# Moving the numerator of seven channel tiles in eight from VectorE to ScalarE and GpSimd in a recurrence stage, with one more token tile measured on VectorE

## Chip, cores and metric

One core of one Trainium2 chip. The metric is the device time of one execution in microseconds (us); less is better. Engines: TensorE (PE in the rows, PEld for its weight loads), VectorE (DVE), ScalarE (ACT), GpSimd (POOL), and SyncE (SP), which only issues transfers here.

## What is computed

Input x has 8 batches of 512 tokens and 1024 channels. Each batch goes through a layernorm, a recurrence over its tokens for each channel, and a quantised two-layer network:

```python
k = _layernorm(x);  v = ctx_2048                       # (8, 512, 1024)
# per batch and channel, over the tokens t; w = -exp(time_decay), u = time_first
y_t = (aa + e^(u+k_t) * v_t) / (bb + e^(u+k_t))        # (written with a running maximum in the reference)
aa, bb = e^w * aa + e^k_t * v_t,  e^w * bb + e^k_t
x = x + tanh(g_xattn) * y
h = gelu(quant_linear(_layernorm(x), w1, b1))          # int8 values, one scale over the whole tensor; 4096 columns
x = x + tanh(g_ffn) * quant_linear(h, w2, b2)
```

## The kernel before

The program is written engine by engine, each engine's instructions in the order in which they run; semaphores (`wait_ge`, `then_inc`) join the engines, and nothing reorders the work afterwards. It has three stages: the recurrence (to about 325 us), the first linear layer with its gelu (to about 800 us; a ramp that takes the first 512 columns of each batch, and then groups of 1024 tokens), and the second linear layer (16 blocks of 256 tokens, each of seven products).

**The recurrence.** For each of 8 batches the kernel goes through 8 channel tiles of 128 channels (tile s of batch b; tile number n = 8b + s). `exp_k` on ACT makes e^k (`EK`, half a batch of channels at a time), `ekv` on POOL (L577) multiplies it into v. TensorE transposes both (`kv_transpose`, L1431), so that channels lie on the partitions and the 512 tokens along the row, into two PSUM banks for the numerator and the denominator; two such pairs of banks alternate. VectorE's `scan` (L938) copies the first column of both (L945), runs two scans of 511 elements (L947), and forms numerator and denominator together, state + e^u times the PSUM value, in one operation of 128x1024 (L952) into `ND`, of which there are two. ACT's `reciprocal` (L748) makes 1/denominator by Ln and Exp; POOL's `divide` (L584) multiplies; TensorE's `y_product` (L1443) transposes back onto x; and every second tile ACT's `y_out` (L729) copies the sum x + y out of PSUM with row sums.

Between tiles the engines do other things. VectorE measures two of the next batch's four token tiles for the layernorm (`x_bn`, L966) and ACT the other two (`x_sums`, `x_squares`, L694 and L704); POOL makes the coefficients from them (`x_coefs`, L558, eight small operations). For the batch before, VectorE makes the mean of the new rows (`x2_mean`, L955), ACT squares (`x2_square`, L738), and VectorE takes maxima (`x2_largest`, L1004). In the last batch POOL also rounds four weight tiles (`round_weights`, L549).

**The joints.** After the last batch TensorE transposes the rounded weights, VectorE evicts them (`evict_w1a`, L1000), and TensorE runs `WARM_X` = 30 products whose results aren't used (L1521) while the other engines find the quantisation scale. Then come the first products in two halves (`first_half`, L1494). At the start of the second layer VectorE makes the sums and differences of operands of block 0 (`first_forms`, L1367) and rounds those of block 1 (`round_h`, L1280); ACT scales parts of h (`scale_h`, L887) and copies two results (`copy_e5`, `copy_u2`, L900 and L905), the second of which TensorE waits for before it goes on.

## Time and profile before

| | us |
|---|---|
| three executions, median (lowest to highest) | 1203.16 (1201.75 to 1206.14) |
| the profiled execution, its own time | 1203.02 |
| its span, first to last instruction | 1201.2 |
| TensorE busy | 1085.3 (90%) |
| VectorE busy | 931.5 (78%) |
| ScalarE busy | 628.2 (52%) |
| GpSimd busy | 402.3 (33%) |

The busy shares are means over stages with different limits, so the profile is read by stage, on the engines' rows in order of time. Times in rows count from the start of the span; 1.8 us of the execution lie outside it. A row's duration is that of the operation from its start to its end; the next operation on the engine often starts a little before that end, so the step from one start to the next is read as well. "Granted clock" is the share of its full speed that TensorE was given.

### The profile page before, as it was taken

How to read it: one execution, taken by the hardware profiler on the slowest of the kernel's cores; microseconds unless marked ns; L12 is line 12 of the kernel's file. 1: busy time of each engine (PE TensorE's matmuls, PEld its weight loads, DVE VectorE, ACT ScalarE, POOL GpSimd, SP SyncE). 2: the span in 40 equal slices, each digit the busy share in tenths (PEclk: the TensorE clock that was granted, in tenths of full speed). 3: DMA queues.
4: the chain of work that ended last, by engine and by line, in shares of the span. 5: the costliest groups of instructions: out<-in, count | busy, mean ns of one | idle time of the engine just before them, and what ended most of it. 6: DMA issues, size and time to landing. Idle time of an engine off the chain costs nothing.

```text
span 1201.2 us, 18223 instructions
## 1 busy us (share of the span) xinstructions
PE 1085.3 (90%) x5415; PEld 594.4 (49%) x5415; DVE 931.5 (78%) x1189; ACT 628.2 (52%) x944; POOL 402.3 (33%) x357
## 2 busy tenths in 40 slices
PE   3777777766779999999999999998999999999998
PEld 2766666656555444444444444433444444444443
DVE  6999999999878667564646464898888788878883
ACT  5788888886678433333333333354454445444530
POOL 2655556554401232423222332601321122112311
PEclk9888888998789999999999999999999999999999
DMA  7343535433118999898899889995877777777752
GB/s 280 141 166 116 210 144 205 169 121 131 70 44 225 282 302 336 257 287 236 278 261 279 274 248 288 276 305 199 291 243 249 257 284 248 258 249 283 254 192 105
DMA packets 196099, 271.54 MB, mean 226 GB/s; under 512 B 82992, under 2 KB 148576, under 8 KB 194272
## 3 DMA queue, kind: packets, MB, share of 16 engines
q1 hardware_dynamic: 196064, 271.12, 68.5%
q8 instruction: 16, 0.26, 0.1%
q14 instruction: 19, 0.16, 0.0%
HBM read 151.54 MB, written 100.66 MB: 210 GB/s over the span
## 4 chain that ended last, share of the span: by engine, by line
PE 69%; DVE 11%; issue 9%; ACT 5%; POOL 3%; DMA 2%; SPq 1%; ACTq 0%; DVEq 0%; POOLq 0%
PE psum L1542 28%; PE psum L1573 27%; DVE arena L947 4%; PE psum L1586 4%; PE psum L1492 4%; DVE arena L952 3%; PE psum L1418 2%; PE psum L1441 1%; DMA arena<-arena 1%; ACT arena L751 1%; ACT arena L744 1%; POOL arena L587 1%; POOL arena L582 1%; PE psum L1501 1%; PE psum L1445 1%
## 5 line engine op out<-in xcount | busy, mean ns | idle before, releaser
L1542 PE MATMUL psum<-arena 128*128 128x512 bf16 x1776 | 383.6, 379 | 0.0
L1573 PE MATMUL psum<-arena 128*128 128x512 f16 x1520 | 332.5, 380 | 4.6 <-ACT arena L908 4.6
L1542 PEld LDWEIGHTS psum<-arena 128*128 128x128 bf16 x1776 | 173.8, 98 | 209.3
L870 ACT ACTIVATE arena<-psum,cols,sc 128x1024 f32<-128x1024 f32 x111 | 133.7, 1204 | 252.3 <-PE psum L1542 246.5
L1573 PEld LDWEIGHTS psum<-arena 128*128 128x128 f16 x1520 | 149.0, 98 | 185.5 <-ACT arena L908 5.1
L1204 DVE TENSOR_REDUCE hmax<-arena 128x1024 f32 (+1 forms) x111 | 134.5, 1218 | 135.8 <-ACT arena L870 135.4
L891 ACT ACTIVATE arena<-arena,one 128x1024 f32<-128x1024 f32 x125 | 152.7, 1237 | 85.5 <-DMA arena<-h_spill 82.9
L676 POOL TENSOR_TENSOR arena<-arena 128x1024 f32<-128x1024 f32 x32 | 83.7, 2624 | 301.4 <-DMA arena<-x_spill 280.5
L947 DVE TENSOR_TENSOR_SCAN arena<-dec,psum 128x511 f32<-128x511 f32 x128 | 148.3, 1200 | 0.3 <-issue 0.3
L1286 DVE TENSOR_SCALAR arena<-arena 128x1024 f16<-128x1024 f32 x128 | 115.8, 909 | 41.7 <-ACT arena L891 41.6
L1418 PE MATMUL psum<-identf,arena 128*128 128x128 f32 x505 | 82.1, 316 | 48.6 <-DVE arena L952 27.7
L587 POOL TENSOR_TENSOR arena<-arena 128x512 f32<-128x512 f32 x64 | 81.4, 1272 | 113.1 <-ACT arena L752 112.4
L1445 PE MATMUL psum<-arena 128*128 128x128 f32 x512 | 77.5, 298 | 42.6 <-POOL arena L587 42.3
L1445 PEld LDWEIGHTS psum<-arena 128*128 128x128 f32 x512 | 69.7, 206 | 54.5 <-POOL arena L587 52.8
L1418 PEld LDWEIGHTS psum<-identf,arena 128*128 128x128 f32 x505 | 67.9, 163 | 55.1 <-DVE arena L952 40.3
L550 POOL TENSOR_SCALAR arena<-arena,iw 128x1024 f32<-128x1024 f32 x32 | 35.9, 1122 | 173.5 <-DVE sc L1135 173.5
L952 DVE SCALAR_TENSOR_TENSOR arena<-psum,eu,arena 128x1024 f32<-128x1024 f32 x64 | 82.2, 1284 | 3.3 <-PE psum L1445 0.7
L582 POOL TENSOR_TENSOR arena<-arena 128x512 f32<-128x512 f32 x60 | 75.2, 1276 | 17.9 <-ACT arena L726 17.9
L1441 PE MATMUL psum<-arena,identf 128*128 (+1 forms) x256 | 78.3, 461 | 0.0
L751 ACT ACTIVATE arena<-arena,lsc 128x512 f32<-128x512 f32 x64 | 46.3, 723 | 53.1 <-DVE arena L952 52.4
L552 POOL TENSOR_SCALAR arena<-arena 128x1024 f16<-128x1024 f32 (+1 forms) x64 | 68.7, 1073 | 12.5 <-POOL arena L550 12.5
L898 ACT ACTIVATE psum<-psum 128x512 f32<-128x512 f32 x16 | 9.3, 582 | 109.0 <-PE psum L1586 109.0
(150 smaller groups left out, 1184.2 us busy)
## 6 DMA issues: line engine op xcount, KB each, us to landing
arena<-h_spill SPq DMA_DIRECT2D x128, 512.0 KB, 4.5
h_spill<-arena SPq DMA_DIRECT2D x112, 512.0 KB, 4.4
arena<-in_L_ffn_w_dram SPq DMA_DIRECT2D x36, 512.0 KB, 4.8
arena<-in_ctx_dram SPq DMA_DIRECT2D x16, 1024.0 KB, 11.2
x_spill<-arena SPq DMA_DIRECT2D x8, 2048.0 KB, 6.6
arena<-x_spill SPq DMA_DIRECT2D x32, 512.0 KB, 5.5
out_dram<-arena SPq DMA_DIRECT2D x32, 512.0 KB, 2.8
arena<-in_x_dram SPq DMA_DIRECT2D x7, 2048.0 KB, 8.0
```

The lines of the kernel that those rows point to most:

```text
L587: nc.gpsimd.tensor_tensor(nd[:, 0, :], nd[:, 0, :], nd[:, 1, :], ALU.mult).then_inc(y_ready, 1)
L870: nc.scalar.activation(HST[slot].rearrange("p (a s) -> p a s", a=2), psum[:, 2 * (slot % 2):2 * (slot % 2) + 2, :], ACT.Gelu, scale=sc1[:, ...
L891: nc.scalar.activation(h_part(B, q8), h_part(B, q8), ACT.Identity, scale=ish, bias=magic_c).then_inc(hn_ready, 1)
L947: nc.vector.tensor_tensor_scan(out=STATE[:, a, 1:T], data0=dec[:, s:s + 1].to_broadcast([P, T - 1]), data1=kv[:, a, 0:T - 1], initial=0.0, ...
L952: nc.vector.scalar_tensor_tensor(out=ND[s % 2], in0=kv, scalar=eu[:, s:s + 1], in1=STATE[:, :, 0:T], op0=ALU.mult, op1=ALU.add).then_inc(n ...
L1204: nc.vector.tensor_reduce(hmax[:, bass.ds(RAMP_GELU + g, 1)], HST[slot], axis=AX, op=ALU.max, apply_absolute_value=True).then_inc(h_max, 1)
L1286: nc.vector.tensor_scalar(dst.rearrange("p t i s -> p i t s"), h_part(B, q8).rearrange("p i (t s) -> p i t s", t=2), -MAGIC, None, ALU.add ...
L1418: last = nc.tensor.transpose(dst(i), src(i), ident)
L1441: nc.tensor.matmul(y_at(t, p), identf[:, :], x_at(b)[:, t, p * PW:(p + 1) * PW], start=(t % 2 == 0), stop=False, skip_group_check=True)
L1445: last = nc.tensor.matmul(y_at(t, p)[:, at:at + P], ND[s % 2][:, 0, t * P:(t + 1) * P], TGI, start=False, stop=True, skip_group_check=True)
L1542: last = nc.tensor.matmul(bank(2 * (slot % 2) + h), W1S[jj][:, c, :], xqT(2 * tg_ + h)[:, c, :], start=(c == 0), stop=(c == NC - 1))
L1573: last = nc.tensor.matmul(bank(k), lhs[:, i, :], rhs[:, i, :], start=(i == 0 and not onto), stop=(i == KH - 1), skip_group_check=onto)
```

## The change

Seven of the eight channel tiles (`BY_POOL`, all but s = 4) get their numerator in another way. ACT scales the numerator's PSUM bank by e^u into one buffer `NUM` (`scale_num`), ahead of the reciprocal of the tile before; POOL adds the state to it (`add_state`) ahead of the tile's `divide`. VectorE still runs both scans, the denominator's first, and waits for ACT's scaling before it touches the numerator's bank; its last operation then covers the denominator alone, 128x512. The state has two buffers for the numerator's half. The other parts: VectorE measures three of the next batch's token tiles and ACT one; `x2_mean` goes to POOL and ACT in tile 3; one of the maxima moves from tile 5 to tile 6; `WARM_X` is 44; after the last batch TensorE transposes three weight tiles before the last `y_product`, VectorE evicts three before `x2_mean`, and all four transposes of the first token tiles come before `first_half`; in the second layer's block 0 ACT does `copy_u2` right after `copy_e5`, and VectorE does four `round_h` of block 1 inside `first_forms`.

```diff
-        STATE = words(12288, 2 * T).rearrange("p (a s) -> p a s", a=2)
+        STATE = [words(at, n).rearrange("p (a s) -> p a s", a=2)[:, :, 0:T] for at, n in ((12800, 1024), (12288, 2048))]
+        NUM = words(15872, T)
-        DVE_TILES, ACT_TILES = range(2), range(2, NT)
+        DVE_TILES, ACT_TILES = range(3), range(3, NT)
+        BY_POOL = (0, 1, 2, 3, 5, 6, 7)
+        def split_before(n_batch, s):
+            return len(BY_POOL) * n_batch + sum(k < s for k in BY_POOL)
-        X2_MAX = {4: (0,), 5: (1,), 7: (2, 3)}
+        X2_MAX = {4: (0,), 6: (1,), 7: (2, 3)}
-        WARM_X = 30
+        WARM_X = 44
...
+                def add_state(b, s):
+                    pool.wait_ge(scans, 3 * (NC * b + s) + 3)
+                    pool.wait_ge(num_act, split_before(b, s) + 1)
+                    ge(pool, y_T, NC * b + s - 1)
+                    nc.gpsimd.tensor_tensor(ND[s % 2][:, 0, :], NUM, STATE[s % 2][:, 0, :], ALU.add
+                                            ).then_inc(num_pool, 1)
+                def x2_mean(b):
+                    pool.wait_ge(x2_ready, X2_PER * (b + 1))
+                    link(nc.gpsimd.tensor_tensor(acc[:, :, 0:2], acc[:, :, 0:2], acc[:, :, 2:4], ALU.add))
+                    nc.gpsimd.tensor_tensor(x2s[:, :], acc[:, :, 0], acc[:, :, 1], ALU.add).then_inc(sum_ready, 1)
...
                     for s in range(NC):
+                        if s in BY_POOL:
+                            add_state(b, s)
                         if s < 2:
                             ekv(b, gen, par, 1, (2 * s, 2 * s + 1))
+                        if s == 3 and not first:
+                            x2_mean(b - 1)
                         if s == 3 and not last:
                             x_coefs(b + 1, 1 - par)
...
+                def scale_num(b, s):
+                    n = NC * b + s
+                    act.wait_ge(kv_T, n + 1)
+                    ge(act, num_pool, split_before(b, s))
+                    nc.scalar.activation(NUM, bank(2 * (s % 2)), ACT.Identity, scale=eu[:, s:s + 1]
+                                         ).then_inc(num_act, 1)
                 def batch(b, gen_next, par, first, last):
                     for s in range(NC):
+                        if s < NC - 1:
+                            if s + 1 in BY_POOL:
+                                scale_num(b, s + 1)
+                        elif not last and 0 in BY_POOL:
+                            scale_num(b + 1, 0)
                         reciprocal(NC * b + s, s)
...
+                        if s == 3 and not first:
+                            x2_mean(b - 1)
...
                     copy_e5(B)
+                    if first:
+                        copy_u2(B)
                     if more:
                         scale_h(B + 1, (4, 5))
-                    copy_u2(B)
+                    if not first:
+                        copy_u2(B)
...
+                    if s in BY_POOL:
+                        nc.vector.tensor_copy(state[:, 1, 0:1], kv[:, 1, 0:1])
+                        scan_one(state, kv, s, 1)
+                        dve.wait_ge(num_act, split_before(b, s) + 1)
+                        nc.vector.tensor_copy(state[:, 0, 0:1], kv[:, 0, 0:1]).then_inc(scans, 1)
+                        scan_one(state, kv, s, 0)
...
-                        if s == 2 and not first:
-                            x2_mean(b - 1)
...
                 evict_w1a(0)
                 evict_w1a(1)
+                evict_w1a(2)
                 x2_mean(LAST)
-                evict_w1a(2)
                 evict_w1a(3)
...
                     dve.wait_ge(hs_ready, 4)
+                    for q8 in range(4):
+                        round_h(1, q8, 1)
...
-                y_product(LAST, NC * NB - 1, NC - 1)
                 pe.wait_ge(nd_ready, NC * NB)
                 for i in range(G0):
+                    if i == G0 - 1:
+                        y_product(LAST, NC * NB - 1, NC - 1)
                     pe.wait_ge(w1a_b, i + 1)
...
-                for t in range(3):
+                for t in range(NT):
                     xq_transpose(0, t)
                 first_half(0)
-                xq_transpose(0, 3)
```

Where the new instructions stand is shown at three places. All large buffers are parts of one tensor, `arena`, so rows are told apart by their lines and by the semaphores that they wait for.

GpSimd, tiles 0 to 3 of the first batch, before (L582 is `ekv`, L587 `divide`; the last row stands for two divisions):

```order
L582 TENSOR_TENSOR arena<-arena 128x512 [waits ek_ready,v_ld1]
L582 TENSOR_TENSOR arena<-arena 128x512 [waits ek_ready]
L587 TENSOR_TENSOR arena<-arena 128x512 [waits recip]
L582 TENSOR_TENSOR arena<-arena 128x512 [waits ek_ready,v_ld1]
L582 TENSOR_TENSOR arena<-arena 128x512 [waits ek_ready]
L587 TENSOR_TENSOR arena<-arena 128x512 [waits recip] x2
```

GpSimd, tiles 1 and 2 in the changed kernel (L590 is `add_state`, L603 `ekv`, L610 `divide`):

```order
L590 TENSOR_TENSOR arena<-arena 128x512 [waits num_act,scans]
L603 TENSOR_TENSOR arena<-arena 128x512 [waits ek_ready,v_ld1]
L603 TENSOR_TENSOR arena<-arena 128x512 [waits ek_ready]
L610 TENSOR_TENSOR arena<-arena 128x512 [waits num_pool,recip]
L590 TENSOR_TENSOR arena<-arena 128x512 [waits y_T,num_act,scans]
L610 TENSOR_TENSOR arena<-arena 128x512 [waits num_pool,recip]
```

An addition now stands ahead of each division, and the multiplications of `ekv`, where there are any, stand between the two.

ScalarE, tiles 1 and 2 of the first batch, changed kernel: L793 is `scale_num`, L785 and L786 the Ln and Exp of `reciprocal`, L738 `x_squares`.

```order
L793 ACTIVATE arena<-psum,eu 128x512 [waits num_pool,kv_T]
L785 ACTIVATE arena<-arena,lsc 128x512 [waits nd_ready]
L786 ACTIVATE arena<-arena,lbi 128x512 [waits act_own]
L738 ACTIVATE arena,bnm<-arena,m 128x1024 [waits act_stat]
L793 ACTIVATE arena<-psum,eu 128x512 [waits num_pool,kv_T]
L785 ACTIVATE arena<-arena,lsc 128x512 [waits nd_ready]
```

Before, the Ln stood here without L793 in front; now each Ln, except those of tile 3 and of the last tile of all, stands behind a scaling for the next tile, which waits for POOL's addition (num_pool).

ScalarE in block 0 of the second layer, before: L891 is `scale_h`, L903 `copy_e5`, L908 `copy_u2`.

```order
L903 ACTIVATE arena<-psum 128x512 [waits mm2]
L891 ACTIVATE arena<-arena,one 128x1024 [waits hf_ld0]
L891 ACTIVATE arena<-arena,one 128x1024 [waits hf_ld1]
L908 ACTIVATE arena<-psum 128x512 [waits mm2]
L891 ACTIVATE arena<-arena,one 128x1024 [waits hf_ld2]
```

In the changed kernel the L908 row stands directly behind the L903 row, ahead of the two that wait for loads.

## Rows read from the trace of the kernel before

**Rows 1.** Busy time by engine, clock: first batch, a steady one (stretch first).

```profile
19.74:52.65 32.91, 24.05 (x138) 21.46 (x137) 31.85 (x39) 22.77 (x49) 20.37 (x23) 0.92 0.33 118
...
100.62:137.88 37.26, 28.01 (x160) 24.57 (x160) 36.37 (x46) 32.25 (x75) 21.61 (x24) 0.86 0.46 170
```

**Rows 2.** VectorE in order of time (start, length), tile 4 of that batch.

```profile
108.55 0.16 DVE L945 COPY arena<-psum 128x2 f32<-128x2 f32 x1
108.62 2.32 DVE L947 TENSOR_TENSOR_SCAN arena<-dec,psum 128x511 f32<-128x511 f32 x2
110.97 1.28 DVE L952 SCALAR_TENSOR_TENSOR arena<-psum,eu,arena 128x1024 f32<-128x1024 f32 x1
112.17 1.21 DVE L1006 TENSOR_REDUCE mx<-arena 128x1024 f32 x1
```

**Rows 3.** VectorE in order of time, one token tile measured.

```profile
131.44 1.27 DVE L970 BATCH_NORM_STATS2 bns<-arena 128x6 f32 x2
```

**Rows 4.** GpSimd in order of time, tiles 3 to 5 of that batch.

```profile
107.82 0.19 POOL L566 TENSOR_SCALAR bnm<-m 128x2 f32<-128x2 f32 x1 [0.62 <-ACT rstd L718]
...
110.65 1.26 POOL L587 TENSOR_TENSOR arena<-arena 128x512 f32<-128x512 f32 x1
113.98 1.28 POOL L587 TENSOR_TENSOR arena<-arena 128x512 f32<-128x512 f32 x1 [2.07 <-ACT arena L752]
115.21 2.52 POOL L582 TENSOR_TENSOR arena<-arena 128x512 f32<-128x512 f32 x2
```

**Rows 5.** ScalarE in order of time, tiles 3 and 4 of that batch.

```profile
109.86 1.13 ACT L744 ACTIVATE arena<-arena,nm 128x1024 f32 x1
...
110.99 0.36 ACT L735 ACTIVATE arena<-psum 128x256 f32 x1
...
112.42 0.73 ACT L751 ACTIVATE arena<-arena,lsc 128x512 f32<-128x512 f32 x1
```

**Rows 6.** ScalarE, two lines: count, length min/median/max in ns.

```profile
L833 ACT ACTIVATE arena<-psum,cols,sc x32: 763/777/780, 348.6 to 407.0; 128x512 f32 x20, 128x512 f32<-128x512 f32 x12
...
L898 ACT ACTIVATE psum<-psum x16: 582/582/582, 806.0 to 1175.9; 128x512 f32<-128x512 f32 x16
```

**Rows 7.** End of the recurrence in order of time: POOL, PE, ACT, DVE, ACT.

```profile
315.71 1.12 POOL L550 TENSOR_SCALAR arena<-arena,iw 128x1024 f32<-128x1024 f32 x1
...
318.28 1.27 POOL L587 TENSOR_TENSOR arena<-arena 128x512 f32<-128x512 f32 x1 [0.20 <-ACT arena L752]
...
319.60 2.08 PE L1445 MATMUL psum<-arena 128*128 128x128 f32 x8 [2.60 <-POOL arena L587]
...
321.83 0.38 ACT L735 ACTIVATE arena<-psum 128x256 f32<-128x256 f32 x1 [2.17 <-PE psum L1445]
...
324.03 0.16 DVE L959 TENSOR_REDUCE x2s<-acc 128x4 f32<-128x16 f32 x1
...
324.49 1.12 ACT L812 ACTIVATE psum<-arena,nm 128x1024 f32<-128x1024 f32 x1 [1.09 <-DVE nm L960]
```

**Rows 8.** TensorE in order of time, warm-up and first products.

```profile
325.64 6.65 PE L1521 MATMUL psum<-arena 128*128 128x512 bf16 x30 [1.20 <-DVE arena L1002]
...
338.95 6.17 PE L1501 MATMUL psum<-arena 128*128 128x256 bf16 x32
...
347.40 3.66 PE L1501 MATMUL psum<-arena 128*128 128x256 bf16 x32
```

**Rows 9.** Busy time by engine, then clock, first of these halves.

```profile
338.00:345.00 7.00, 6.88 (x41) 5.29 (x42) 3.87 (x8) 5.69 (x6) 1.37 (x2) 0.57 0.00 0
```

**Rows 10.** Second layer, block 0, in order of time: PE, ACT, DVE.

```profile
810.12 7.07 PE L1573 MATMUL psum<-arena 128*128 128x512 f16 x32
821.76 12.22 PE L1573 MATMUL psum<-arena 128*128 128x512 f16 x48 [4.58 <-ACT arena L908]
...
818.69 2.53 ACT L891 ACTIVATE arena<-arena,one 128x1024 f32<-128x1024 f32 x2 [4.33 <-DMA arena<-h_spill]
...
827.11 0.70 DVE L1347 TENSOR_TENSOR psum<-psum,arena 128x512 f32<-128x512 f32 x1
```

More of the change, by code:

```diff
@@ L937, in _, with scan_one, scan @@
                 own = Lagged(dve, dve_own)
-                def scan(n, s):
-                    kv = psum[:, 2 * (s % 2):2 * (s % 2) + 2, :]
+                def scan_one(state, kv, s, a):
+                    nc.vector.tensor_tensor_scan(out=state[:, a, 1:T], data0=dec[:, s:s + 1].to_broadcast([P, T - 1]),
+                                                 data1=kv[:, a, 0:T - 1], initial=0.0, op0=ALU.mult, op1=ALU.add
+                                                 ).then_inc(scans, 1)
+                def scan(b, n, s):
+                    kv, state = psum[:, 2 * (s % 2):2 * (s % 2) + 2, :], STATE[s % 2]
@@ L943, in scan @@
                     dve.wait_ge(kv_T, n + 1)
                     ge(dve, nd_ready, n)
-                    nc.vector.tensor_copy(STATE[:, :, 0:1], kv[:, :, 0:1]).then_inc(scans, 1)
-                    for a in range(2):
-                        nc.vector.tensor_tensor_scan(out=STATE[:, a, 1:T], data0=dec[:, s:s + 1].to_broadcast([P, T - 1]),
-                                                     data1=kv[:, a, 0:T - 1], initial=0.0, op0=ALU.mult, op1=ALU.add
-                                                     ).then_inc(scans, 1)
@@ L950, in scan @@
-                    dve.wait_ge(scans, 3 * n + 3)
+                    if s - 2 in BY_POOL:
+                        dve.wait_ge(num_pool, split_before(b, s - 2) + 1)
+                    elif s < 2 and s + NC - 2 in BY_POOL:
+                        ge(dve, num_pool, split_before(b - 1, s + NC - 2) + 1)
+                    if s in BY_POOL:
+                        nc.vector.tensor_copy(state[:, 1, 0:1], kv[:, 1, 0:1])
[3 more added lines that the diff above has]
+                        scan_one(state, kv, s, 0)
+                    else:
+                        nc.vector.tensor_copy(state[:, :, 0:1], kv[:, :, 0:1]).then_inc(scans, 1)
+                        for a in range(2):
+                            scan_one(state, kv, s, a)
@@ L951, in scan @@
+                    part = slice(1 if s in BY_POOL else 0, 2)
+                    dve.wait_ge(scans, 3 * n + (2 if s in BY_POOL else 3))
                     ge(dve, y_T, n - 1)
-                    nc.vector.scalar_tensor_tensor(out=ND[s % 2], in0=kv, scalar=eu[:, s:s + 1],
-                                                   in1=STATE[:, :, 0:T], op0=ALU.mult, op1=ALU.add
+                    nc.vector.scalar_tensor_tensor(out=ND[s % 2][:, part, :], in0=kv[:, part, :], scalar=eu[:, s:s + 1],
+                                                   in1=state[:, part, :], op0=ALU.mult, op1=ALU.add
@@ L1011, in batch @@
                         n = NC * b + s
-                        scan(n, s)
+                        scan(b, n, s)
                         if s in DVE_TILES and not last:
@@ L1061, in _ @@
                 with dve.Fori(0, (NB - 2) // 2) as it:
-                    own.enter(2 * (X_LINKS + 1), it)
+                    own.enter(2 * X_LINKS, it)
                     batch(2 * it + 1, it + 1, 1, False, False)
@@ L1328, in block_dve @@
                         by_scale(2, 0)
-                    if more:
+                    if more and not first:
                         round_h(B + 1, 0, nx)
@@ L1334, in block_dve @@
                         for q8 in (1, 2, 3):
-                            round_h(B + 1, q8, nx)
+                            if not first:
+                                round_h(B + 1, q8, nx)
                         form_s13(B + 1, nx, 0)
```

45 lines of the change are left out of this document (26 added, 19 removed).

## The prediction

> **What bounds the kernel now.** I read the busy time by engine in stretches first, then each engine's instructions in order of time at the places that the change touches. In the recurrence VectorE sets the pace: it is busy for 36.37 of the 37.26 us of a steady batch and for 31.85 of the 32.91 us of the first, while TensorE, ScalarE and GpSimd have 28.01, 32.25 and 21.61 us of work in 37.26 [rows 1]. Behind the recurrence comes a chain through all engines (last division, product, copy out, mean, squares) until the first linear layer starts [rows 7, 8], and after that TensorE is busy nearly always, so what counts there are its few gaps: one is the 4.58 us in block 0 of the second layer [rows 10].
>
> **What VectorE gains.** A tile takes it 0.07 us from copy to scans, 2.35 for the scans and 1.20 from the combining operation to the next, 3.62 in all [rows 2]. A split tile has two copies (0.14), two scan steps (half of 2.32 each, 2.3 together) and a combining operation of half the width. For that I take 0.67, between 0.60 (half of 1.20) and 1.20; it is nearest to half, because the work goes by elements and only a fixed part of some 0.14 remains. That is 3.1, so 0.51 less; over seven tiles 3.6. The third token tile adds 1.27 [rows 3], the mean of two small steps leaves (0.35). VectorE alone would need 37.26 - 3.6 + 1.27 - 0.35 = 34.6 us a batch.
>
> **What the others are given.** POOL gets seven additions, each the size of a division (a step of 1.23 from 113.98 to 115.21) [rows 4], so its work rises from 21.61 to 21.61 + 7 x 1.24 + 0.7 = 31.0. ScalarE loses one token tile's sum and square (about 2.2) and gets seven scalings. Their length is not in the trace: a plain copy of that shape takes 0.58, a gelu with a column each for scale and bias 0.78 [rows 6]. The scaling has one column, so I take the middle, 0.68, and a step of 0.60; 0.50 and 0.70 are the ends. The Trainium skill (ScalarE: Activation LUTs, section What ACT_TABLE_LOAD costs) gives 186 ns plus 0.833 ns an element plus 93 ns for each column operand; my estimate from it is 0.71, which would add about 0.7 us to the whole sum below.
>
> **The loop that this closes.** The work fits on each engine, but not the order. There is one buffer `NUM`, so the scaling of tile s+1 waits for the addition of tile s. On ScalarE the reciprocal of tile s stands behind that scaling. On POOL the division of tile s waits for that reciprocal, and the addition of tile s+1 stands behind the division. So from one addition to the next everything is in series:
> - Plain tiles (2 and 7): addition 1.27, handover 0.05 (POOL's end at 319.55 to TensorE's start at 319.60 [rows 7]), scaling 0.60, Ln, Exp and handover 1.56 (112.42 [rows 5] to 113.98 [rows 4]), division 1.24: 4.72.
> - Tiles with `ekv` (0, 1, 5, 6): POOL has four such steps in a row, 4 x 1.24 = 4.96; ScalarE's part is hidden beside them.
> - Tiles 3 and 4 together (4 has no addition): addition 1.24, the mean's two small steps on POOL 0.70 (the eight of the coefficients take 2.83 from 107.82 to 110.65 [rows 4]), the mean on ScalarE with its handover 0.35, then what stands there in order: square 1.13, copy out 1.43 [rows 5], scaling 0.60, reciprocal of tile 4 and handover 1.56, division 1.24: 8.25. POOL's own work (the coefficients too) is shorter, 7.25.
>
> A steady batch takes 4 x 4.96 + 2 x 4.72 + 8.25 = **37.5 us against 37.26**: VectorE's 34.6 are under it, and VectorE will wait for the scaling instead. Six such batches: +1.6. The first batch has no squares; there tiles 3 and 4 take 7.0 (reciprocal of tile 3 done 2.2 after its addition starts, then 1.43, 0.60, 1.56 and 1.24), so 36.3 against 32.91: +3.4. In the last batch POOL rounds weights too, 2.57 a piece (315.71 to 318.28 [rows 7]), and these stand in the loop behind the divisions of tiles 4, 5 and 6: two tiles with `ekv` 9.92, tile 2 4.72, tiles 3 and 4 8.25 + 2.57, tiles 5 and 6 2 x (4.72 + 2.57), last addition and division 2.51, 42.6 in all. From the first addition, 2.8 us after the copy at 19.74, the last division ends at 22.5 + 36.3 + 225.2 + 42.6 = 326.6, where it ended at 319.55: **+7.0 us**.
>
> **The joints.** The mean of the last batch waited behind two evictions until 324.03, though the copy out was done some 0.6 earlier; it now stands ahead of one of them: **-0.6**. The first half of the first products took 6.17 us where the second, of the same work, took 3.66 [rows 8]: the granted clock was 0.57 around it [rows 9], which is the lower level of 1.2 GHz most of the time, after TensorE had been idle from 332.3, the end of the warm-up. With 44 products and a warm-up that starts later (it waits for the fourth weight tile, as late as the divisions), it lasts until about when the first transposes can start, so I expect the upper level: -2.5. That the fourth transpose no longer stands behind the first half gives another 0.6: **-3.1**, or -0.6 if the clock falls all the same. In block 0 TensorE stops at 817.19 and goes on at 821.76, when ScalarE has copied a result, behind two scalings that waited 4.33 for a transfer [rows 10]. The copy now comes first: TensorE can go on 3.9 earlier, and its three products need not take 12.22 where 10.6 is their time at full clock (48 of 7.07/32). But the third of them waits for VectorE's sum at 827.11 [rows 10], and before it began at about 830.5. If that sum is as late as before, 2.7 is gained; if it comes 1.9 earlier, as ScalarE's next scaling would allow, 4.6. I take **-3.5**. The removed clearing of the state and the moved identity lie where VectorE waits for x anyway; if that cover were gone, the clearing would gain 1 us.
>
> **Sum.** +7.0 - 0.6 - 3.1 - 3.5 = -0.2 on the profiled execution's 1203.02 (span 1201.2 and 1.8 outside), so 1202.8; the median of the three executions shown is 0.14 above the profiled one: **1203.0 us**, no change that can be told: 0.5%, 6 us, is about what a measurement of this kernel can tell from none.
>
> **Rivals.**
> *VectorE still sets the pace.* For it: state and `ND` have two buffers each, and the scaling is wanted only after the first scan. A batch would take 34.6 (six times -2.7), the first 30.6, the last about 3.5 less: -22 in place of +7.0, and 1174. Against it: the loop is closed by the order on three engines, every piece of it but the scaling stands in the rows, and no piece can run ahead. Chance 0.05. A milder case, with scalings of 0.58, POOL steps of 1.22 and the joints at their best, gives 37.5 - 0.6 a batch and 1197; with what I have overlooked in that direction, faster by over 6 us has 0.12 more.
> *The handovers are dearer (slower than before).* I took 0.05 to 0.08 where the loop passes between POOL and ScalarE. ScalarE's copy out started 0.15 after TensorE's end (321.68 to 321.83 [rows 7]). At that price the plain tiles cost 0.2 more each and tiles 3 and 4, with four handovers, 0.4: 0.8 a batch, 6.4 in eight, 1209.4. From 0.15 a handover on this is slower by more than 0.5%; if the clock also falls in the first products, from 0.12. For it: in the loops many waits have register values and instructions of their own ahead of the operation. Against it: a division started 0.08 after ScalarE's Exp ended, and some of the waits added here can be taken while POOL still works on the operation before. Chance 0.22.
> *The clock falls in the warm-up's wake:* +2.5, 1205.5, inside the forecast's bounds.
>
> **Numbers.** Forecast within 0.5%: 0.61; faster 0.17 (0.05 + 0.12); slower 0.22. The range 1197 to 1210.5 reaches to both neighbours' nearer ends; outside it remain VectorE's pace with a little of the milder case, and handovers above 0.16.
>
> **What would show it.** In the changed trace a steady batch should last 37.2 to 38 us, POOL's rows should follow each other as addition, (two multiplications), division with hardly a gap in tiles 0, 1, 5 and 6 and about 2.1 of waiting for ScalarE's Exp in 2 and 7, and VectorE should show idle time ended by ScalarE's scaling. The last division should end near 326, the first half of the first products take 3.7, and the gap in block 0 fall under 1 us, with a new one before its last product. A batch near 34.6 with VectorE full would overthrow the loop; gaps over 0.15 at the handovers would bear out the slower rival.

## The result, and the profile after

The change is slower: a median of 1207.65 us (19 executions, 1204.63 to 1211.22) against 1202.46 (19, 1201.31 to 1206.14); the ratio is 1.0040, 95% interval 1.0030 to 1.0049, which is +4.8 us (+3.6 to +5.9). The forecast was 1203.0 and no change. The time lies in its range and within 0.5%, but the point is 4.7 us low, and the loss is a real one. The profiled execution of the change is the shortest of its 19: 1204.63, span 1202.8. So the profile shows +1.6 where the median shows +5; both need an answer.

How far the profiled execution of the change lies behind that of before, at five places (start times in the two traces):

| place | before | change | behind by |
|---|---|---|---|
| last division ends (L587, now L610) | 319.55 | 325.22 | +5.7 |
| first product of the ramp (L1492, now L1560) | 352.89 | 354.45 | +1.6 |
| block 0 of the second layer starts (L1586, now L1653) | 801.54 | 802.65 | +1.1 |
| block 1 starts | 833.82 | 832.76 | -1.1 |
| block 2 starts | 857.99 | 859.68 | +1.7 |

From block 2 on both take 24.17 a block. The recurrence lost 5.7 of the 7.0 that were forecast, the joints gave back 4.1 where 3.7 were forecast, and block 0 gained 2.2, which block 1 took away again with 0.6 more.

Busy time by engine in two stretches of the change, the first batch and a steady one, from one first addition to the next (columns as in [rows 1]):

```profile
22.12:58.24 36.12, 27.49 (x150) 24.70 (x151) 29.89 (x49) 26.63 (x53) 30.03 (x32) 0.86 0.30 109
95.72:133.28 37.56, 26.46 (x162) 23.60 (x160) 33.81 (x53) 34.17 (x79) 30.41 (x34) 0.86 0.45 170
```

A steady batch takes 37.56 where 37.26 stood [rows 1], and VectorE is now busy for only 33.81 of it: it lost 2.56 us of work, and the batch did not get shorter. GpSimd in order of time, tiles 2 to 5 (L590 addition, L610 division, L595 and L596 the mean's two steps):

```profile
105.55 1.28 POOL L590 TENSOR_TENSOR arena<-arena 128x512 f32<-128x512 f32 x1
108.99 1.27 POOL L610 TENSOR_TENSOR arena<-arena 128x512 f32<-128x512 f32 x1 [2.16 <-ACT arena L786]
110.22 1.26 POOL L590 TENSOR_TENSOR arena<-arena 128x512 f32<-128x512 f32 x1
111.45 0.20 POOL L595 TENSOR_TENSOR acc<-acc 128x8 f32<-128x8 f32 x1
...
114.87 1.26 POOL L610 TENSOR_TENSOR arena<-arena 128x512 f32<-128x512 f32 x1
117.52 1.29 POOL L610 TENSOR_TENSOR arena<-arena 128x512 f32<-128x512 f32 x1 [1.38 <-ACT arena L786]
118.75 1.28 POOL L590 TENSOR_TENSOR arena<-arena 128x512 f32<-128x512 f32 x1
```

This is the loop: from one addition to the next 4.67 in tile 2 (4.72 forecast) and 8.53 in tiles 3 and 4 together (8.25). ScalarE in the same stretch, in order of time (L793 scaling, L785 and L786 Ln and Exp, L769 mean, L778 square); the first two rows belong to tile 2, the others to the longer leg:

```profile
106.86 0.69 ACT L793 ACTIVATE arena<-psum,eu 128x512 f32<-128x512 f32 x1 [0.28 <-POOL arena L590]
...
108.19 0.72 ACT L786 ACTIVATE arena<-arena,lbi 128x512 f32<-128x512 f32 x1
...
112.23 0.21 ACT L769 ACTIVATE nm<-x2s 128x4 f32 x1 [1.20 <-POOL x2s L596]
112.80 1.15 ACT L778 ACTIVATE arena<-arena,nm 128x1024 f32 x1 [0.36 <-ACT nm L769]
...
115.38 0.70 ACT L793 ACTIVATE arena<-psum,eu 128x512 f32<-128x512 f32 x1
115.94 0.74 ACT L785 ACTIVATE arena<-arena,lsc 128x512 f32<-128x512 f32 x1
```

The scaling takes 0.70 with a step of 0.56, and the mean with its two handovers 0.77 (112.03, the end of L596, to 112.80) where 0.35 was taken. These 0.42, less what the mean's two small steps on GpSimd and the scaling took below their prices (0.13 and 0.04), are the 0.28 by which this leg is longer. The joints, TensorE in order of time (L1589 warm-up, L1569 the two halves of the first products):

```profile
329.84 11.02 PE L1589 MATMUL psum<-arena 128*128 128x512 bf16 x43 [1.19 <-DVE arena L1069]
340.70 1.06 PE L1485 MATMUL psum<-identb,arena 128*128 128x128 bf16 x16
342.70 0.62 PE L1485 MATMUL psum<-identb,arena 128*128 128x128 bf16 x8 [0.94 <-DVE arena L1174]
...
344.36 3.66 PE L1569 MATMUL psum<-arena 128*128 128x256 bf16 x32
...
348.74 3.66 PE L1569 MATMUL psum<-arena 128*128 128x256 bf16 x32
```

The warm-up (43 of its 44 products are in the trace) now ends where the first transposes start, and the first half takes 3.66 where it took 6.17 [rows 8]. Block 0 of the second layer, TensorE, answering to [rows 10]:

```profile
818.98 7.08 PE L1640 MATMUL psum<-arena 128*128 128x512 f16 x32 [0.69 <-ACT arena L957]
829.29 3.63 PE L1640 MATMUL psum<-arena 128*128 128x512 f16 x16 [3.23 <-DVE psum L1412]
832.76 3.62 PE L1653 MATMUL psum<-arena 128*128 128x512 f16 x16
836.88 10.53 PE L1640 MATMUL psum<-arena 128*128 128x512 f16 x48 [0.51 <-DVE arena L1384]
```

The gap of 4.58 is 0.69 now, and a new one of 3.23 stands ahead of the last product, which waits for VectorE's sum (L1412). VectorE and GpSimd in the same place say why:

```profile
814.63 1.29 DVE L1459 TENSOR_TENSOR arena<-arena 128x1024 f16<-128x1024 f16 x2
...
827.94 0.69 DVE L1384 TENSOR_TENSOR arena<-psum,arena 128x512 f32<-128x512 f32 x1 [5.36 <-POOL arena L703]
828.55 0.69 DVE L1412 TENSOR_TENSOR psum<-psum,arena 128x512 f32<-128x512 f32 x1
```

```profile
799.82 0.38 POOL L697 PARTITION_ALL_REDUCE one<-one  x1 [17.95 <-DVE one L1336]
825.50 4.64 POOL L703 TENSOR_TENSOR arena<-arena 128x1024 f32<-128x1024 f32 x2 [25.30 <-issue]
```

VectorE stands ahead of its sum for 5.36 us, because `to_out` (L1384) needs GpSimd's first addition of the bias (`add_bias`, L703). That addition waits for eight forms. They are complete at 815.92 (the end of L1459), and it starts at 825.50, 9.6 us later, with "issue" as its releaser: nothing that the profile shows held it.

### The profile page after: what moved, and what is told of

Read it like the earlier page. It is cut to its first block, busy times and chain, and to the rows that moved or that the text cites. A ratio compares the mean times of both kernels' runs of the same rounds, so it can differ in the third digit from the quotient of the medians.

```text
span 1202.8 us, 18675 instructions
## 1 busy us (share of the span) xinstructions
PE 1075.3 (89%) x5386; PEld 589.2 (49%) x5429; DVE 899.3 (75%) x1251; ACT 645.2 (54%) x979; POOL 474.8 (39%) x427
## 4 chain that ended last, share of the span: by engine, by line
PE 68%; issue 12%; POOL 11%; DMA 2%; DVE 2%; ACT 2%; SPq 1%; POOLq 0%; DVEq 0%; ACTq 0%
PE psum L1609 29%; PE psum L1640 26%; PE psum L1653 4%; PE psum L1560 4%; POOL arena L590 4%; POOL arena L610 3%; POOL arena L603 2%; PE psum L1512 2%; PE psum L1485 2%; DMA arena<-arena 1%; PE psum L1508 1%; PE psum L1589 1%; ACT arena L754 1%; POOL arena L560 1%; PE psum L1569 1%
## 5 line engine op out<-in xcount | busy, mean ns | idle before, releaser
L703 POOL TENSOR_TENSOR arena<-arena 128x1024 f32<-128x1024 f32 x32 | 85.6, 2690 | 300.0 <-DMA arena<-x_spill 274.6
L992 DVE TENSOR_TENSOR_SCAN arena<-dec,psum 128x511 f32<-128x511 f32 x128 | 152.7, 1207 | 0.0
L1512 PE MATMUL psum<-tgi,arena 128*128 128x128 f32 x512 | 78.3, 300 | 72.3 <-POOL arena L610 72.2
L1350 DVE TENSOR_SCALAR arena<-arena 128x1024 f16<-128x1024 f32 x128 | 109.8, 862 | 42.7 <-ACT arena L940 42.7
L1512 PEld LDWEIGHTS psum<-tgi,arena 128*128 128x128 f32 x512 | 70.0, 209 | 85.0 <-POOL arena L610 83.7
L558 POOL TENSOR_SCALAR arena<-arena,iw 128x1024 f32<-128x1024 f32 x32 | 35.9, 1123 | 173.1 <-DVE sc L1199 173.1
L1485 PE MATMUL psum<-identf,arena 128*128 128x128 f32 x505 | 76.0, 300 | 29.3 <-POOL arena L603 15.8
L610 POOL TENSOR_TENSOR arena<-arena 128x512 f32<-128x512 f32 x64 | 81.6, 1275 | 49.1 <-ACT arena L786 48.4
L1485 PEld LDWEIGHTS psum<-identf,arena 128*128 128x128 f32 x505 | 65.0, 155 | 31.4 <-issue 25.2
L590 POOL TENSOR_TENSOR arena<-arena 128x512 f32<-128x512 f32 x56 | 71.5, 1276 | 20.7 <-DVE arena L992 20.1
L603 POOL TENSOR_TENSOR arena<-arena 128x512 f32<-128x512 f32 x60 | 75.1, 1274 | 0.0
L558 POOL TENSOR_SCALAR arena<-arena,one 128x1024 f32<-128x1024 f32 x32 | 38.8, 1213 | 73.1 <-DVE one L1059 61.6
```

Source lines behind the costliest of these rows:

```text
L590: nc.gpsimd.tensor_tensor(ND[s % 2][:, 0, :], NUM, STATE[s % 2][:, 0, :], ALU.add).then_inc(num_pool, 1)
L603: nc.gpsimd.tensor_tensor(v, v, EK[hf][:, t, :], ALU.mult).then_inc(ekv_ready, 1)
L610: nc.gpsimd.tensor_tensor(nd[:, 0, :], nd[:, 0, :], nd[:, 1, :], ALU.mult).then_inc(y_ready, 1)
L992: nc.vector.tensor_tensor_scan(out=state[:, a, 1:T], data0=dec[:, s:s + 1].to_broadcast([P, T - 1]), data1=kv[:, a, 0:T - 1], initial=0.0, ...
L1350: nc.vector.tensor_scalar(dst.rearrange("p t i s -> p i t s"), h_part(B, q8).rearrange("p i (t s) -> p i t s", t=2), -MAGIC, None, ALU.add ...
L1485: last = nc.tensor.transpose(dst(i), src(i), ident)
```

## The experiments

**The three parts, each alone.** `recur_only` is the kernel before with everything of the change but these lines (cut at the dots), which stay as before; `joints_only` is the kernel before with the first four of these pieces, `layer2_only` with the last three:

```diff
-        WARM_X = 30
+        WARM_X = 44
...
-                y_product(LAST, NC * NB - 1, NC - 1)
+                    if i == G0 - 1:
+                        y_product(LAST, NC * NB - 1, NC - 1)
...
-                for t in range(3):
+                for t in range(NT):
                     xq_transpose(0, t)
                 first_half(0)
-                xq_transpose(0, 3)
...
+                evict_w1a(2)
                 x2_mean(LAST)
-                evict_w1a(2)
...
+                    if first:
+                        copy_u2(B)
...
-                    if more:
+                    if more and not first:
                         round_h(B + 1, 0, nx)
...
+                    for q8 in range(4):
+                        round_h(1, q8, 1)
```

Expected of the first:

> The kernel before with the change's recurrence alone (three token tiles on VectorE, numerators of seven tiles by ScalarE and GpSimd, mean on GpSimd); warm-up, the order ahead of the first products, the eviction order and block 0 of the second layer are as before. Theory A (the parts add, and the profiled execution of the change shows them rightly): the last division ends 5.7 us later than before and nothing behind it gains, so the time is before + 5.7. Theory B (the surplus of some 3.6 us by which the other executions of the change exceed the profiled one arises in the recurrence): before + 8 to 10. Theory C (my prediction's term): before + 7.0. If the surplus arises behind the recurrence, before + 5 to 7 with a spread as small as that of the kernel before.

Measured: 1209.56 against 1201.85, ratio 1.0055 (1.0038 to 1.0071): +6.6 us, +4.6 to +8.5. The term of +7.0 stands, and this trace shows why the profile of the change flattered it. From the first scan to the end of the last division it takes 307.8 (20.41 to 328.25), the change's profile 305.7, the kernel before 299.7. Of the difference of 2.1, 1.8 lies in the first two batches. What GpSimd waited for from 20 to 136 us (in total, times, longest), one row of `recur_only`, then one of the change:

```profile
POOL arena L590 <- PE psum L1506: 2.2, 3, 1.1
```

```profile
POOL arena L590 <- PE psum L1512: 0.4, 1, 0.4
```

The additions also wait for TensorE's product of two tiles before; in a closed loop each such wait is paid in full: they are 1.8 more in `recur_only`, and so are the two batches. These waits end there at 45.2, 60.5 and 88.7, in or up to 1.7 us behind stretches in which the granted clock was 0.50 (42.6 to 46.1, 52.9 to 59.7, 80.2 to 87.0). From 60 to 98 us, `recur_only`, the change and the kernel before:

```profile
60.00:98.00 38.00, 28.51 (x166) 25.90 (x166) 33.48 (x52) 33.76 (x78) 30.12 (x33) 0.82 0.40 148
```

```profile
60.00:98.00 38.00, 26.94 (x166) 24.09 (x164) 34.22 (x53) 34.73 (x80) 30.98 (x34) 0.87 0.45 170
```

```profile
60.00:98.00 38.00, 28.43 (x159) 24.89 (x159) 37.07 (x46) 32.98 (x75) 22.36 (x25) 0.82 0.44 167
```

At 0.82 the second batch of `recur_only` took 38.5 (from last division to last division) where the change at 0.87 took 37.4. It is not the mean clock that decides: `bias_early` below also has 0.82 from 60 to 98, but its waits lie outside this batch, which took 37.4. The kernel before, without the loop, took 35.8 at 0.82, against 35.2 in `layer2_warm` below at 0.91.

> The kernel before with the change's joints alone: 44 warm-up products, the last product behind three weight transposes, the mean ahead of the third eviction, all four transposes ahead of the first products. My prediction's term is -3.7 (0.6 for the mean, 2.5 for the clock, 0.6 for the order). By the profiled execution of the change, where the lag shrank from 5.7 at the last division to 1.5 at the third product group, -4.2. Rival: with the last division some 6 us earlier relative to the weight tiles than in the change, the warm-up (11 us long) would end after the first transposes could start and hold them up, so the gain is 0 to -1.

Measured: 1199.74 against 1201.85, ratio 0.9977 (0.9965 to 0.9989): -2.8, -1.3 to -4.2. From the end of the last division to the ramp it takes 28.9 us (319.84 to 348.78), the change 29.2, the kernel before 33.3. The rival falls, and -3.7 is in the interval.

> The kernel before with the change's block 0 of the second layer alone (the copy ahead of two scalings on ScalarE, four roundings of block 1 moved into the first forms on VectorE). My prediction's term is -3.5 (bounds -2.7 to -4.6). Theory A, from the profile of the change: TensorE's gap of 4.58 falls to 0.7, but GpSimd's first addition of the bias comes 4 to 5 us later against the blocks, VectorE waits about 5 us for it, TensorE waits about 3.2 ahead of its last product of block 0 and 2.4 more in block 1, so the net is +0.3 to +0.8.

Measured: 1202.44, ratio 1.0000 (0.9987 to 1.0013): nothing, where -3.5 stood. The gaps of block 0 are those of theory A: 0.69 and 3.31. GpSimd's addition starts at 824.11, and blocks 0 and 1 take 57.26 (801.18 to 858.44) where they took 56.45 before. One thing differs from the change here, the last product of block 0:

```profile
827.90 6.53 PE L1579 MATMUL psum<-arena 128*128 128x512 f16 x16 [3.31 <-DVE psum L1351]
```

It takes 6.53 where it takes 3.63 in the change, because the granted clock was 0.50 (the level of 1.2 GHz) from 827.0 to 833.8, behind the idle time of 3.31; in the change it stayed 1.00 behind 3.23. Part of the 57.26 is thus the clock's.

By the ratios the parts add to +3.8, by the medians to +6.2 (7.7 - 2.1 + 0.6); the change itself is +4.8 and +5.2. So the parts account for the loss within their intervals, and what the forecast missed is block 0's 3.5.

**What holds GpSimd's first addition.** `bias_early`:

```diff
-                pool.wait_ge(hs_ready, 8)
+                pool.wait_ge(hs_ready, 4)
```

> The change, but GpSimd's first addition of the bias waits for half of the forms (count 4 in place of 8), so its wait is met some 5 us earlier. Theory A (a wait of GpSimd's first addition took the gain of block 0; the addition starts a fixed 7 to 10 us after its wait is met): it starts near 818 to 821 where it started at 825.5, VectorE's wait of 5.36 us goes, TensorE's gap of 3.23 ahead of the last product of block 0 falls under 1 and those of 0.51 and 1.90 in block 1 go: change - 3 to - 4.5. Rival: the addition can only start when VectorE pauses (in the change VectorE ran without a pause until 822.6), so it starts near 822.6 at the earliest or in the pause of 0.3 near 820, whenever its wait is met: change - 0 to - 2.

Measured: 1205.92, ratio 1.0021 (1.0010 to 1.0031) where the change has 1.0040 (1.0030 to 1.0049): 2.3 us under it by the ratios, 1.7 by the medians. The count of four is there at 817.96 in its trace (VectorE's L1450, 816.67 + 1.29); the addition starts at 825.72, 7.8 later, while VectorE works without a pause. So it does not need VectorE to stop, and the rival falls. The gap ahead of the last product is 0.55; block 1's stays at 1.73.

`pool_warm`:

```diff
                 nc.gpsimd.partition_all_reduce(hms, hmr, P, RMAX).then_inc(hmr_ready, 1)
+                nc.gpsimd.tensor_scalar(pool_word, magic_c, 1.0, 0.0, ALU.mult, ALU.add)
```

> The change, with one small operation on GpSimd (128x1, its result unused) right behind the second all-reduce over partitions, as the kernel has it already behind the first one, where that small operation starts 7.1 us after the all-reduce. Theory A (the first ordinary instruction of GpSimd behind an all-reduce pays some 7 to 10 us before it starts, and in the second layer this is what holds the first bias addition, 9.6 us after its wait was met): the small operation pays it while GpSimd has nothing to do, the bias addition then starts within 0.3 us of the end of the forms (8), some 9 us earlier than in the change, VectorE's wait of 5.36 and TensorE's gap of 3.23 go, and those of block 1 shrink: change - 2.5 to - 5. Rival (the addition waits for a pause of VectorE, or each wait of GpSimd on that semaphore is late by itself): it starts 7 us or more after the end of the forms as now, change +- 1.

Measured: 1204.95, ratio 1.0031 (1.0017 to 1.0045), 1.1 under the change by the ratios, 2.7 by the medians; the intervals overlap, so that the time of the whole shows no gain and the trace has to. GpSimd, then VectorE, in order of time:

```profile
804.34 0.38 POOL L697 PARTITION_ALL_REDUCE one<-one  x1 [17.64 <-DVE one L1337]
813.91 0.37 POOL L698 TENSOR_SCALAR one<-one 128x1 f32<-128x1 f32 x1 [9.20 <-issue]
820.73 5.86 POOL L704 TENSOR_TENSOR arena<-arena 128x1024 f32<-128x1024 f32 x2 [6.45 <-DVE arena L1460]
```

```profile
819.20 1.29 DVE L1460 TENSOR_TENSOR arena<-arena 128x1024 f16<-128x1024 f16 x2
820.40 1.22 DVE L1304 TENSOR_TENSOR arena<-arena 128x2048 f16<-128x2048 f16 x1
821.53 2.84 DVE L1466 TENSOR_SCALAR arena<-arena,one 128x1024 f32<-128x1024 f32 x1
```

The small operation pays 9.20 with nothing waiting for it, and the addition starts 0.24 after the forms (820.49 to 820.73), as theory A has it. Blocks 0 and 1 take 54.46 against 57.03 in the change, both at the full clock. The Trainium skill (GPSIMD Engine Reference, section 2.1 Instruction dispatch) says that the first call of freshly loaded code on GpSimd pays about 6 us that no instruction of the profile shows; the trace agrees in kind and shows 9.20. What the time is spent on no run here shows.

`layer2_warm` is `layer2_only` with the same small operation.

> The kernel before with the change's block 0 of the second layer and the small operation of GpSimd behind the second all-reduce. Theory A (the late first addition took the whole gain of block 0): TensorE's gap before the last product of block 0 goes from 3.31 to under 1.6 and the one in block 1 stays under 2, so before - 2 to - 3.5, where the edit alone gave 0. Rival (the gain is lost elsewhere, to loads of block 1 that come no earlier): before - 1 to + 0.5.

Measured: 1200.19 against 1201.72, ratio 0.9990 (0.9978 to 1.0002): -1.2, +0.2 to -2.6. In its trace blocks 0 and 1 take 53.32 (800.68 to 854.00), 3.1 less than before and 3.9 less than the edit alone, of which part was the clock. So the mechanism is shown in the blocks; as a time of the whole the gain can't be told from none. The two blocks in the traces, in us:

| run | block 0 | block 1 | both |
|---|---|---|---|
| before | 32.28 | 24.17 | 56.45 |
| change | 30.11 | 26.92 | 57.03 |
| `layer2_only` | 33.09 | 24.17 | 57.26 |
| `bias_early` | 28.59 | 26.07 | 54.66 |
| `pool_warm` | 28.45 | 26.01 | 54.46 |
| `layer2_warm` | 28.43 | 24.89 | 53.32 |

In the kernel before, too, a granted clock of 0.50 from 821.9 to 825.3 is in block 0, behind the idle 4.58: its three products took 12.22 [rows 10].

`five_warm_u2` (on five split tiles and the small operation, which follow) copies ahead of the scalings in every block:

```diff
                     copy_e5(B)
-                    if first:
-                        copy_u2(B)
+                    copy_u2(B)
                     if more:
                         scale_h(B + 1, (4, 5))
-                    if not first:
-                        copy_u2(B)
```

> Five split tiles and the small operation, and in every block of the second layer, not only in block 0, ScalarE copies the result ahead of the two scalings that wait for a transfer. Theory A (the gap of 1.67 to 1.93 us in block 1 is the copy standing behind two scalings whose loads come late): that gap goes under 0.3 and no later block shows a new one, - 1.2 to - 1.9 against the kernel without this edit. Rival (the two scalings, now behind the copy, make VectorE's forms late in each block): new gaps of TensorE in the later blocks, + 0 to + 10.

Measured: 1181.16 against 1182.35 without it, their intervals (0.9811 to 0.9838 and 0.9825 to 0.9854) overlapping. In the trace block 1 has no gap any more and blocks 0 and 1 take 52.94 against 54.83; no later block shows a gap. So block 1's 1.9 was the copy behind two scalings, whose loads come late.

**Does the loop set the pace?** `two_num` (its main lines):

```diff
-        NUM = words(15872, T)
+        NUM = [words(15872, T), words(E_W + 2048 + 512, T)]
...
-                    ge(act, num_pool, split_before(b, s))
+                    ge(act, num_pool, split_before(b, s) - 1)
```

> The change with two buffers for the numerator, so that the scaling of a tile waits for the addition two split tiles earlier (ScalarE's token sums write their unused output to one slot instead of two, to make room). Theory A (the loop through the one buffer sets the pace of the recurrence): the loop opens, a steady batch takes 35.5 to 35.7 by a recurrence worked out with the durations of the trace, the last division ends 14 to 17 us earlier, change - 10 to - 17. Rival (the pace is set elsewhere: by the additions' wait for TensorE's products or by GpSimd's 31 us of work with its fixed order): a batch stays at 37 to 37.6 and the time within 2 us of the change.

Measured: 1197.99, ratio 0.9963 (0.9948 to 0.9977): 9.3 us under the change by the ratios (9.7 by the medians), and under the kernel before. The buffer was the loop's link, but the gain is under what was expected: the six steady batches take 35.9 to 38.1, 37.0 in the mean, where theory A had 35.5 to 35.7. Over five of them GpSimd's divisions wait for ScalarE's Exp for 19.7 us where they waited 30.0 in the change. VectorE's longest wait there:

```profile
DVE arena L1024 <- PE psum L1517: 9.7, 10, 1.7
```

Its combining operation still waits for TensorE's product, whose division comes late from GpSimd; in the change this wait was 8.9. So a second limit stands close behind the one buffer.

`five_tiles`:

```diff
-        BY_POOL = (0, 1, 2, 3, 5, 6, 7)
+        BY_POOL = (0, 1, 2, 4, 7)
```

> The change with five split tiles (0, 1, 2, 4, 7) in place of seven (0, 1, 2, 3, 5, 6, 7). VectorE gets two full combining operations more (+1.0 us a batch), GpSimd two additions less, and the loop is interrupted behind tiles 2, 4 and 5, where GpSimd has the coefficients and two of the four multiplications. Theory A (the loop sets the pace): a steady batch falls to about 35.0 (VectorE's own work), the last division ends some 20 us earlier, change - 14 to - 20, faster than the kernel before by about 10 to 15. Rival (VectorE or a fixed cost of the splitting sets the pace): a batch of 37.5 + 1.0, change + 5 or more.

Measured: 1184.77, ratio 0.9871 (0.9853 to 0.9889): 20.3 us under the change by the ratios (22.9 by the medians). A batch:

```profile
124.51:159.63 35.12, 25.59 (x152) 22.73 (x151) 34.60 (x52) 32.80 (x77) 28.08 (x32) 0.85 0.48 182
```

VectorE, with two full operations more, is busy for 34.60 of 35.12. Fewer split tiles are faster, because the loop no longer closes in every tile.

`no_split` has `BY_POOL = ()`.

> The change with no split tile (every numerator on VectorE, as before), the third token tile still on VectorE and the mean on GpSimd. Theory A (my prediction's prices for VectorE: +1.27 for the token tile, -0.35 for the mean's two steps): VectorE needs 37.26 + 0.9 a batch and sets the pace: a batch of 38.0 to 38.2, the last division some 6 us later than before, and with the joints about change + 0 to + 2. Rival (the third token tile costs VectorE nothing because it idles 0.9 a batch): a batch of 37.3, change - 5 to - 6.

Measured: 1205.56, ratio 1.0030 (1.0018 to 1.0042). A batch takes 37.99 with VectorE busy for 37.26 of it: with the third token tile the batch is 0.73 longer and VectorE's work 0.89 (37.26 against 36.37 [rows 1]), where 0.92 was worked out (1.27 - 0.35). Seven split tiles (1207.65) are no better than none.

`five_tiles_warm` and `five_warm_two_num` add the small operation, and then the two buffers.

> The two edits of the runs before together: five split tiles, and the small operation behind the second all-reduce. They lie in different stages, so theory A has their gains add: change - 17 to - 25. If the earlier end of the recurrence is taken back where the weight tiles or the stores of the first linear layer set the pace, clearly less than the sum.

> Five split tiles and the small operation, and two buffers for the numerator. Theory A (with five tiles the loop is open and VectorE sets the pace at 35.0 a batch): a steady batch stays at 35.0 and the time within 3 us of the kernel with one buffer; the first batch may be 1 to 2 shorter. Rival (the loop still costs something in every batch): a batch under 34.6 and 4 us or more less.

Measured: 1182.35 (0.9840, 0.9825 to 0.9854) and 1178.79 (0.9819, 0.9806 to 0.9832). Steady batches take 35.0 and 34.9; the first, from its first scan to the end of its last division, 36.6 and 34.6.

**The clock behind the warm-up.** `warm30` is the change with `WARM_X = 30`.

> The change with 30 warm-up products again in place of 44. Theory A (my prediction: the longer warm-up keeps TensorE's clock up into the first products): the warm-up ends some 3.5 us earlier, TensorE idles some 3 to 7 us, the granted clock falls and the first halves of the first products take 4.5 to 6 us in place of 3.66: change + 1.5 to + 2.5. Rival (what the joints gain comes from the order of the transposes and the earlier mean): the halves stay near 3.7, change +- 0.5.

Measured: 1207.22, ratio 1.0054 (1.0040 to 1.0068), not to be told from the change (1.0030 to 1.0049). The trace shows part of theory A: TensorE idles for 2.55 behind the warm-up, the granted clock is 0.50 from 342 to 346 (1.00 in the change), the first half takes 4.57, and from the last division to the ramp it is 30.6 against 29.2. So in the trace the longer warm-up is worth 1.4, not 2.5, and the rest of the joints' gain is order; as a time of the whole it can't be told from none.

**The change once more.**

> The change itself once more, for a second profile beside the first. If the three parts measured alone add (+7.7, -2.1 and 0), before + 5 to + 6. Where its profiled execution is 2 us or more longer than the first one (1204.63), theory A has the difference in the first two batches (additions of GpSimd that wait 0.3 to 1.1 us for a product of TensorE at the lower clock) and in the last stores of the first linear layer; rival: in block 0 and 1 of the second layer.

Measured: 1207.45, ratio 1.0046 (1.0029 to 1.0063). Its profiled execution was again a short one (1205.01), with 305.6 from first scan to last division; 305.6 also in `warm30`, but 307.4 to 307.8 in `recur_only`, `bias_early` and `pool_warm`, whose additions waited 1.9 to 2.4 for TensorE. So the first two batches hold some 2 us of the executions' spread. The expected case of a long execution did not come up; what else the long ones hold stays open. A candidate is the clock in block 0: its last product took 5.31 in `two_num` and 5.28 in `five_tiles`, behind idle times of 3.68 and 3.43, and 3.63 in both profiles of the change.

**All that gained.** `five_all` is `five_warm_two_num` with the edit of `five_warm_u2`.

> Five split tiles, the small operation, two buffers for the numerator, and the copy ahead of the two scalings in every block. The three later edits lie in different stages, so they should add: 1178.8 less 1.2 to 1.9, about 1177 to 1178, faster than the kernel before by 24 us. Rival: the copy's gain of block 1 is taken back by later loads, 1179.

Measured: 1176.57, ratio 0.9789 (0.9776 to 0.9802): 25.4 us (23.8 to 26.9) faster than the kernel before. Blocks 0 and 1 take 52.65.

## Why the prediction was off

- **The loop: right in its mechanism.** A batch of 37.5 was forecast, 37.4 to 37.6 came; the first 36.3 and 36.12, the last 42.6 and 41.95; +7.0, and +6.6 measured alone. The runs that open the loop are faster by 9.3 and 20.3. Handovers took 0.03 (106.83, the end of the addition, to 106.86) to 0.08 (108.91, the end of the Exp, to 108.99), so the rival of dear handovers falls, except at the mean. Overlooked: the additions' wait for TensorE, which costs some 2 us in the executions in which the clock is low at the wrong moment. That the sum came out at 7 has some luck in it: without these waits the change's trace has 5.7, and 6.6 alone has an interval from 4.6 to 8.5. VectorE's idle time was ended mostly by TensorE's products, not by the scaling as forecast.
- **Prices on VectorE and ScalarE: right.** The half-width operation takes 0.73 with a step of 0.64 (0.67 taken), the scaling 0.70 with 0.56 (0.68 and 0.60).
- **The joints: right in sum, one size off.** -3.7 forecast, -2.8 (-1.3 to -4.2) measured alone; the clock's 2.5 is 1.4.
- **The step that failed: "I take -3.5" for block 0.** Alone it measured 0.0. Two things stood against it, and the prediction priced neither.
  - *GpSimd.* The bound of 2.7 assumed that VectorE's sum is no later than before, and the -3.5 that it comes earlier. It came 25.9 us after the block's start (828.55), where it had come 25.6 after it (827.11 [rows 10]): four roundings moved ahead of the last forms delay GpSimd's first addition, which starts 7 to 10 us after its wait is met, and VectorE's `to_out` needs that addition. The prediction traced TensorE, ScalarE and VectorE there and not GpSimd. So block 0 gained 2.2; with the addition in time it gains 3.7 to 3.9 (`bias_early`, `pool_warm`, `layer2_warm`), close to the 3.5 that the prediction took.
  - *Block 1.* It had no term in the sum, and its 24.17 became 26.92: all of block 0's gain went there. Its copy (L957) stands behind scalings that wait for loads. It started 43.7 us after block 0 in the kernel before (its L908, 845.25 against 801.54), 43.5 in `pool_warm` (850.62 against 807.16), 46.0 in the change (848.68 against 802.65). With the addition in time it is as early as before, so that TensorE, being ahead, waits for it.

That the copy is 2.5 later still in the change is the late addition again. On SyncE the loads stand behind the two stores of block 0's output, and the second store waits for VectorE's last `to_out` of that block, which stands behind the one that waited for GpSimd. The change, then `pool_warm` (`to_out`, the two stores, the first load, the scaling that waits for it):

```profile
837.93 0.69 DVE L1384 TENSOR_TENSOR arena<-psum,arena 128x512 f32<-128x512 f32 x1
837.01 2.13 SPq L503 DMA_DIRECT2D out_dram<-arena  x2
839.43 0.37 SPq L445 DMA_DIRECT2D arena<-h_spill  x1
844.98 1.24 ACT L940 ACTIVATE arena<-arena,one 128x1024 f32<-128x1024 f32 x1 [2.98 <-DMA arena<-h_spill]
```

```profile
839.92 0.68 DVE L1385 TENSOR_TENSOR arena<-psum,arena 128x512 f32<-128x512 f32 x1
838.99 2.13 SPq L503 DMA_DIRECT2D out_dram<-arena  x2
841.41 0.36 SPq L445 DMA_DIRECT2D arena<-h_spill  x1
846.94 1.24 ACT L941 ACTIVATE arena<-arena,one 128x1024 f32<-128x1024 f32 x1 [2.97 <-DMA arena<-h_spill]
```

The first load is issued 36.8 us after block 0's start in the change and 34.3 after it in `pool_warm`; the scaling follows 5.5 later in both.

With 0 for -3.5 the sum is +3.3, just under the measured +3.6 to +5.9. The prediction called 0.5% about what a measurement can tell from none; with 19 executions of each kernel the interval is 0.2% wide, so that a loss of 0.4% is clear of it.

## What to carry to other kernels

Work moved off the busiest engine gains nothing if the handovers close a loop through a single buffer: add up the loop's legs first, and split fewer tiles or add a buffer until it opens. When an operation is moved ahead, follow every engine that waits for what it is moved past, also the one that looks idle. Where GpSimd's first operation behind an all-reduce lies on the path, issue a small unused operation at once; here that shortened two blocks by 2.6 us, and its gain in the whole time is within the noise.

## What the runs showed of the hardware

- The first ordinary operation of GpSimd behind an all-reduce started 9.20 us after it with nothing to wait for (`pool_warm`), and 7.07 after an earlier all-reduce (the change, L642); where it had to wait, it started 7.2 (before) to 9.9 us (`two_num`) after its wait was met.
- While GpSimd's two additions of 128x1024 ran, a VectorE operation that takes 0.75 elsewhere took 2.84 (L1466 above), and the next, with two inputs in SBUF, 2.74 where it takes 0.69 elsewhere (L1359). The Trainium skill (SBUF — State Buffer, section SBUF: two separate sides) has GpSimd and a VectorE operation with two SBUF inputs or in a two-port mode lock a shared pair of ports for a whole instruction, so that the later one waits. The trace agrees: the first addition ended at 823.8 and L1466 at 824.4, the second at 826.6 and L1359 at 827.2. Whether L1466 runs in such a mode it does not show.
- Behind nearly equal idle times TensorE's granted clock fell to 0.50 (1.2 GHz) in one trace and stayed 1.00 (2.4 GHz) in another: 3.31 us in `layer2_only`, 3.23 in the change. The 16 matmuls that followed took 6.53 and 3.63.
